# Seven copies of a chunk's fields in DRAM, read in 8 KB runs by 128 partitions at a time

## The chip, the cores and the metric

The kernel runs on one core of one Trainium2 chip. The metric is the device time of one execution in microseconds. The kernel before takes 2538.13 us, the median of three runs (2534.72 to 2543.24).

## The reference

2048 samples look up one row of 16 floats in each of 39 tables; the result is `e`, 2048 x 39 x 16. Three layers (a compressed interaction network) follow, and then a small tower:

```python
x0 = xk = e                                   # (2048, fields, 16)
for W, b in ((w0, b0), (w1, b1), (w2, b2)):   # W: (39, fk, 128), fk = 39, 64, 64
    z = relu(einsum('bhd,bkd,hks->bsd', x0, xk, W) + b)
    # layers 0 and 1: channels 0..63 are the next xk, 64..127 go to the output; layer 2: all go
logit = sum(concatenate(direct), axis=-1)     # over the 16 dims: (2048, 256)
h = concatenate([logit, dense_ctx])           # + 16
y = relu(relu(h @ W_top1) @ W_top2) @ W_top3  # 272 -> 512 -> 256 -> 1
```

All of it is float32. The work is in the einsum: each product of a field of `x0` and a channel of `xk`, times 128 weights.

## The kernel before

The batch is cut into 64 chunks of 32 samples. A chunk's activations are 512 columns (32 samples times 16 dims). A product tile is 128 partitions by 512 columns: VectorE multiplies `xk` (in PSUM, its 64 channels held twice, in both halves of the partitions) with a tile of `x0` that a DMA has laid out to match, and TensorE multiplies the result with 128 x 128 weights and accumulates in `acc`. Layers 1 and 2 have 20 such tiles (64 channels times 39 fields), layer 0 has 7 (`shifts`, pairs of fields, with `own` as the other operand). Two tiles are a group, one VectorE instruction (L599).

Precision is kept in two ways. Groups called whole multiply in full float32, two TensorE instructions a tile (L813). Split groups are cut into a high part (ScalarE, L697) and a low part, product minus high: GpSimd makes it for shared groups (L467), VectorE for own groups (L546, L549). TensorE then needs three faster instructions a tile (L821, L823, L837). The product ring `prod` holds 8 groups, the high ring 4.

The instruction lists of the engines are written out in a fixed order. A step of the loop runs the phases layer 0 of chunk c, layer 2 of chunk c - 1, layer 1 of chunk c; `Fori` repeats eight such steps seven times, with a section before (FIRST) and one after (LAST). `GROUPS` and `ORDER` give the order of VectorE's groups and of TensorE's parts. In layer 1 the group of tiles 18 and 19 comes eighth, and the reduction of `direct` over the dims (L560) right behind it.

The fields come to the tiles through DRAM. GpSimd adds table offsets to the ids (L460) and gathers one field for 128 samples with each indirect DMA (L450), 39 for a block of 4 chunks, three at most behind one low part. TensorE transposes a block (L760, two turns of four), ScalarE copies it to `x0_sb` (L629, which shares its memory with `h1` of the top layers), and SyncE stores it to `x0_dram` (L330). There a chunk has one spare row, 39 fields of 2 KB and the first 24 again. SyncE then loads from there, in this order for each step (`step_loads`): ids for a later block (L315, in two steps of eight), layer 0's data of the next chunk (`load_layer0`), tiles 12 to 19 of this chunk and 0 to 11 of the next (`load_x0`), and in every fourth step the store of a block. `load_layer0` waits first for the block's store when a new block begins (L358), then until `own_last` was copied (L362), then until the chunk's layer 0 products are done (L366).

An x0 load fills four tiles. Tile t has field 2t in partitions 0 to 63 and field 2t + 1 in 64 to 127. So a load is two DMAs over 64 partitions each (L383, L386), every field read by all 64 in a run of 2 KB, and a third for the last tile, which has field 38 in both halves (L389). The ring `x0_rep` holds 32 tiles; a load waits until layer 2 of an earlier chunk has used the slots (L380). VectorE waits for load k (`x0_loaded`) at its first use in layer 1.

The first block doesn't wait for 39 gathers over 128 samples: `first_ids` puts 4 x 10 fields of 32 samples on 128 partitions, and 10 gathers give one chunk. `turn_first`, `take_first_turned` and `store_first_x0` bring these to DRAM chunk by chunk. The top layers run once per pass of the loop on the chunks behind (L769 to L786, in `spare`).

The weights of a tile follow its fields (`tile_weights`, `pair_indices`), which the host prepares as inputs.

## Time and profile before

| what | value |
|---|---|
| median of 3 runs | 2538.13 us |
| profiled execution | 2548.28 us |
| its span | 2546.5 us |
| granted TensorE clock, mean | 0.987 |
| DMA packets, MB, rate | 295893, 507.69, 199 GB/s |
| queue of SyncE's DMAs, share of 16 engines | 82.0% |

The span is the time from the first to the last instruction; some 2 us lie around it. A granted clock of 1 is 2.4 GHz, of 0.5 it is 1.2 GHz. Engines are PE (TensorE), PEld (its weight load), DVE (VectorE), ACT (ScalarE), POOL (GpSimd) and SP (SyncE). The name behind an arrow in a wait is what ended it, inferred from semaphores: where an instruction waits for several, it is put down to the one that came last by the profile, and that can be wrong. A line such as L599 is the line of the kernel.

### The profile page before, as it was taken

Reading aid. Unit: us, or ns where it says so; the run is one execution under the profiler, and the core shown is the slowest. Engines: PE = TensorE matmul, PEld = TensorE weight load, DVE = VectorE, ACT = ScalarE, POOL = GpSimd, SP = SyncE. Lnnn points to the kernel's source line nnn. Section 1 sums busy time; section 2 is a strip of 40 time slices with the busy share of each in tenths; the row PEclk is TensorE's granted clock in tenths of the full one; section 3 lists DMA queues with packets and bytes.
Section 4 is the critical chain, followed back from the end, with each engine's and each line's share of the span. In section 5 each row is a group of like instructions: output and inputs, shape, how many; then the busy total and the mean of one; then the engine's idle time right before and its main releaser. Section 6 shows DMA issues by size and latency. Waiting matters only on the chain.

```text
span 2546.5 us, 31591 instructions
## 1 busy us (share of the span) xinstructions
PE 2432.9 (96%) x7748; PEld 1445.1 (57%) x7748; DVE 2124.7 (83%) x1994; ACT 1192.2 (47%) x1422; POOL 1932.9 (76%) x1208
## 2 busy tenths in 40 slices
PE   3899999999999999999999999999999999999998
PEld 1356555555555555555555556655566555566564
DVE  3689887898978988799887898888897888878993
ACT  1155454454444455445454554454544554444552
POOL 7588886887868878688877888878886887865652
PEclk9899999999999999999999999999999999999998
DMA  7889997988979989788887888969988789879980
GB/s 203 207 213 212 207 213 165 219 209 202 224 168 214 222 205 213 179 209 207 219 209 182 211 210 205 223 161 223 220 207 192 194 214 208 208 175 223 213 188 0
DMA packets 295893, 507.69 MB, mean 199 GB/s; under 512 B 39371, under 2 KB 57195, under 8 KB 295419
## 3 DMA queue, kind: packets, MB, share of 16 engines
q1 hardware_dynamic: 275659, 500.06, 82.0%
q0 software_dynamic: 20000, 5.16, 1.8%
q8 instruction: 82, 1.34, 0.2%
q14 instruction: 136, 1.11, 0.2%
q10 hardware_dynamic: 16, 0.01, 0.0%
HBM read 496.83 MB, written 8.27 MB: 198 GB/s over the span
## 4 chain that ended last, share of the span: by engine, by line
PE 40%; POOL 24%; issue 16%; DMA 7%; SPq 7%; DVE 4%; ACT 1%; POOLq 0%; DVEq 0%; ACTq 0%
PE acc L813 21%; POOL prod_lo L467 15%; POOL emb L450 9%; PE acc L837 6%; PE acc L823 5%; PE acc L821 5%; DVE prod L599 3%; DMA ids_sb<-ids 3%; DMA x_dram<-h 2%; DMA x_rep<-x_dram 2%; SPq L386 2%; SPq L383 1%; SPq L373 1%; SPq L369 1%; ACT prod_hi L697 1%
## 5 line engine op out<-in xcount | busy, mean ns | idle before, releaser
L467 POOL TENSOR_TENSOR prod_lo<-prod,prod_hi 128x1024 fp32r<-128x1024 f32 x562 | 1331.6, 2384 | 416.0 <-ACT prod_hi L697 409.6
L599 DVE TENSOR_TENSOR prod<-x,x_rep 128x1024 f32<-128x1024 f32 x1152 | 1336.8, 1216 | 171.6 <-PE acc L837 82.1
L813 PE MATMUL acc<-prod,w_whole 128*128 128x512 f32 x2944 | 1404.1, 597 | 1.4 <-DVE prod L599 0.9
L697 ACT CAST prod_hi<-prod 128x1024 fp32r<-128x1024 f32 x562 | 589.1, 1048 | 559.6 <-DVE prod L599 423.5
L813 PEld LDWEIGHTS acc<-prod,w_whole 128*128 128x128 f32 x2944 | 558.9, 191 | 426.3 <-issue 349.4
L837 PE MATMUL acc<-prod_lo,w_hi 128*128 128x512 f32 x1316 | 637.8, 554 | 40.5 <-POOL prod_lo L467 40.2
L450 POOL DMA_INDIRECT emb<-table,ids_sb x585 | 556.8, 952 | 137.9 <-issue 117.3
L821 PE MATMUL acc<-prod_hi,w_hi 128*128 128x512 f32 x1316 | 591.1, 449 | 30.0 <-ACT prod_hi L697 29.2
L823 PE MATMUL acc<-prod_hi,w_lo 128*128 128x512 f32 x1316 | 521.7, 396 | 0.0
L837 PEld LDWEIGHTS acc<-prod_lo,w_hi 128*128 128x128 f32 x1316 | 244.9, 189 | 298.5 <-issue 211.6
L821 PEld LDWEIGHTS acc<-prod_hi,w_hi 128*128 128x128 f32 x1316 | 248.0, 188 | 147.9 <-issue 58.2
L697 ACT CAST prod_hi<-own_prod 128x1024 fp32r<-128x1024 f32 x192 | 194.9, 1015 | 254.4 <-DVE own_prod L599 179.9
L823 PEld LDWEIGHTS acc<-prod_hi,w_lo 128*128 128x128 f32 x1316 | 248.8, 189 | 86.9 <-issue 36.3
L599 DVE TENSOR_TENSOR own_prod<-x,x_rep 128x1024 f32<-128x1024 f32 x128 | 157.0, 1227 | 131.9 <-DMA x_rep<-x_dram 96.3
L599 DVE TENSOR_TENSOR prod<-x,shifts 128x1024 f32<-128x1024 f32 (+1 forms) x192 | 194.5, 1040 | 4.5 <-DMA shifts<-x_dram 2.5
L656 ACT ACTIVATE direct<-acc,bias_sb 64x512 f32<-64x512 f32 (+1 forms) x192 | 131.3, 684 | 48.6 <-PE acc L813 36.6
L546 DVE TENSOR_TENSOR prod_lo<-own_prod,prod_hi 128x512 fp32r<-128x512 f32 x192 | 132.1, 688 | 12.2 <-ACT prod_hi L697 9.0
L634 ACT COPY x<-own_sb 128x512 f32<-128x512 f32 x64 | 37.7, 590 | 216.1 <-DVE prod L599 206.9
L549 DVE TENSOR_TENSOR prod_hi<-own_prod,prod_hi 64x512 fp32r<-64x512 f32 (+1 forms) x192 | 132.7, 691 | 2.6
L560 DVE TENSOR_REDUCE sums<-direct 128x64 f32<-128x1024 f32 x64 | 127.5, 1991 | 7.3 <-ACT direct L656 7.3
L651 ACT ACTIVATE x<-acc,bias_sb 64x512 f32<-64x512 f32 x128 | 83.1, 649 | 100.4 <-PE acc L813 98.1
L599 DVE TENSOR_TENSOR own_prod<-spare,shifts 128x1024 f32<-128x1024 f32 x64 | 78.3, 1224 | 45.6 <-PE acc L823 25.8
(46 smaller groups left out, 647.3 us busy)
## 6 DMA issues: line engine op xcount, KB each, us to landing
x_rep<-x_dram SPq DMA_DIRECT2D x576, 512.0 KB, 12.1
shifts<-x_dram SPq DMA_DIRECT2D x384, 256.0 KB, 3.7
x_rep<-x_dram SPq DMA_DIRECT2D x64, 384.0 KB, 10.3
own_last_sb<-x_dram SPq DMA_DIRECT2D x64, 256.0 KB
shifts<-x_dram SPq DMA_DIRECT2D x256, 64.0 KB
own_sb<-x_dram SPq DMA_DIRECT2D x64, 256.0 KB, 4.0
emb<-table,ids_sb POOLq DMA_INDIRECT x585
x_rep<-x_dram SPq DMA_DIRECT2D x64, 128.0 KB, 11.4
```

What stands on the lines that cost most here:

```text
L450: pool.indirect_dma_start(out=to, out_offset=None, in_=table, in_offset=bass.IndirectOffsetOnAxis(ap=rows.bitcast(u32), axis=0),).then_inc ...
L467: nc.gpsimd.tensor_tensor(prod_lo[:, p:p + 2, :], prod[:, p:p + 2, :], prod_hi[:, hi:hi + 2, :].bitcast(f32), ALU.subtract).then_inc(pool_ ...
L546: nc.vector.tensor_tensor(prod_lo[:, p, :], own_prod[:, 0, :], prod_hi[:, hi, :].bitcast(f32), ALU.subtract)
L549: nc.vector.tensor_tensor(prod_hi[at, hi + 1, :], own_prod[at, 1, :], prod_hi[at, hi + 1, :].bitcast(f32), ALU.subtract).then_inc(vector_l ...
L560: nc.vector.tensor_reduce(sums[:, :, at:at + SAMPLES], direct[:, rel % 2, :, :].rearrange("p w (d b) -> p w b d", d=DIM), AX.X, ALU.add).t ...
L599: nc.vector.tensor_tensor(to, x.unsqueeze(1).to_broadcast([128, n, COLS]), operand, ALU.mult).then_inc(prod_ready, 1)
L656: nc.scalar.activation(direct[at, p.chunk % 2, layer // 2, :], z[at, :], ACT.Relu, bias=b[at, :]).then_inc(phase_taken, 1)
L697: nc.scalar.copy(prod_hi[:, hi:hi + 2, :], src).then_inc(hi_ready, 1)
L813: last = nc.tensor.matmul(z, w_whole[:, k, :], prod[:, ring + i, :], start=first and i == 0, stop=final and i == len(g.tiles) - 1)
L821: nc.tensor.matmul(z, w_hi[:, k, :], prod_hi[:, hi + i, :], start=first and i == 0, stop=False)
L823: last = nc.tensor.matmul(z, w_lo[:, k, :], prod_hi[:, hi + i, :], start=False, stop=False)
L837: last = nc.tensor.matmul(z, w_hi[0:rows, k, :], moving, start=False, stop=final and i == len(g.tiles) - 1)
```

## The change

A chunk in DRAM now has its 39 fields seven times in a row, and field 0 once more: 274 rows of 2 KB. Partitions 8i to 8i + 7 of tile t hold field 17i + t (modulo 39) of this row. With 16 groups of 8 partitions each channel meets every field once: channel group i has fields 17i to 17i + 18 in the lower half and the 19 behind them in the upper, and the 39th (17i + 38) in tile 19, which has it in both halves. Successive tiles of a partition are then successive rows, and one DMA over 128 partitions fills four tiles (three at k = 4) with one run of 8 KB (6 KB) for each partition. Tile 19 has two DMAs over 64 partitions. The five main `shifts` tiles come the same way, in one DMA with runs of 10 KB, and one of the four `SHORT_0` loads is left out behind the first chunk. The weights' rows are permuted to match.

A store of a block is four DMAs, one for each chunk, whose source repeats each half field seven times, and one small DMA for the extra row. To make the source contiguous in the other order, columns within a half field are now sample-major (b, then q) instead of dim-major; ScalarE's copies and the reduction of `direct` follow.

The ids of a block are loaded further ahead: block 2 before the loop, the others at steps 4 and 8 of the pass instead of 2 and 6; the ids input has 128 rows of zeros more. The first block is turned and copied in the same layout as the later ones (eight transposes and two copies for each chunk, in `spare` and `x2`), the fourth turn comes later in TensorE's order, and each chunk's store is five DMAs. ScalarE waits for the store of `y` at the next `y` instead of at the end of a pass.

```diff
-
-AGAIN = 24
-X0_ROWS = 1 + FIELDS + AGAIN
+STRIDE, STRIDES = 17, 16
+
+REPEATS = 7
+X0_ROWS = REPEATS * FIELDS + 1
...
-FIRST_TURNS, FIRST_TURNS_AT = {0: 1, 3: 2, 6: 3}, {0: 1, 5: 2, 9: 3}
+FIRST_TURNS, FIRST_TURNS_AT = {0: 1, 3: 2, 8: 3}, {0: 1, 5: 2, 13: 3}
...
-        turned, first_turned = spare, spare[0:HALF_GATHERS * DIM, 1, :]
+        turned, first_turned = spare, [spare[0:2 * FIRST_GATHERS, 1, :], x2[0:2 * FIRST_GATHERS, :]]
...
-        STORES, FIRST_STORES = 2, 3
+        STORES, FIRST_STORES = 1 + PER_BLOCK, 5
...
+        def fields_from(chunk, field, outer, inner, n=1):
+
+            base = x0_dram[bass.ds(chunk, 1), field:1 + field, :]
+            return bass.AP(base.tensor, base.offset, [[outer[0] * COLS, outer[1]],
+                                                      [inner[0] * COLS, inner[1]], [1, n * COLS]])
+
+        def tiles_to(tensor, rows, at, n):
+            return tensor[rows, at:at + n, :].rearrange("p t c -> p (t c)")
...
-            sp.dma_start(ids_sb[:, 1, :], ids[ROWS:2 * ROWS, :]).then_inc(ids_loaded[1], 16)
+            for b in (1, 2):
+                sp.dma_start(ids_sb[:, b % 2, :], ids[b * ROWS:(b + 1) * ROWS, :]).then_inc(ids_loaded[b % 2], 16)
...
-                base = x0_dram[bass.ds(b * PER_BLOCK, 1), 1:2, :]
-                for row, fields in ((0, FIELDS), (FIELDS, AGAIN)):
-                    to = bass.AP(base.tensor, base.offset + row * COLS,
-                                 [[COLS // 2, 2 * fields], [X0_ROWS * COLS, PER_BLOCK], [1, COLS // 2]])
-                    sp.dma_start(to, x0_sb[0:2 * fields].rearrange("p (c n) -> p c n", c=PER_BLOCK)
+                base = x0_dram[bass.ds(b * PER_BLOCK, 1), 0:1, :]
+                chunks = x0_sb.rearrange("p (c n) -> p c n", c=PER_BLOCK)
+                for c in range(PER_BLOCK):
+                    to = bass.AP(base.tensor, base.offset + c * X0_ROWS * COLS,
+                                 [[COLS // 2, 2 * FIELDS], [FIELDS * COLS, REPEATS], [1, COLS // 2]])
+                    sp.dma_start(to, chunks[:, c:c + 1, :].to_broadcast([2 * FIELDS, REPEATS, COLS // 2])
                                  ).then_inc(x0_stored, 16)
+                to = bass.AP(base.tensor, base.offset + REPEATS * FIELDS * COLS,
+                             [[COLS // 2, 2], [X0_ROWS * COLS, PER_BLOCK], [1, COLS // 2]])
+                sp.dma_start(to, chunks[0:2]).then_inc(x0_stored, 16)
...
-                halves = first_x0_sb.rearrange("p c f g b -> p c (f g) b")
+                fours = first_x0_sb[c].rearrange("p (f n) -> p f n", f=4)
                 base = x0_dram[c:c + 1, 0:1, :]
-                for row, p, half, n in ((0, 0, 0, 8), (FIELDS + HALF_GATHERS, 0, 1, 4), (FIELDS + 1, DIM, 0, 1)):
-                    rows = HALF_GATHERS * DIM - p
+                for four in range(4):
+                    row, p = max(FIRST_GATHERS * four - 1, 0), 0 if four else 2
                     to = bass.AP(base.tensor, base.offset + row * COLS,
-                                 [[SAMPLES, rows], [HALF_GATHERS * COLS, n], [1, SAMPLES]])
-                    sp.dma_start(to, halves[p:, c, half:half + n, :]).then_inc(signal, 16)
+                                 [[COLS // 2, 2 * FIRST_GATHERS - p], [FIELDS * COLS, REPEATS], [1, COLS // 2]])
+                    sp.dma_start(to, fours[p:, four:four + 1, :].to_broadcast([2 * FIRST_GATHERS - p, REPEATS, COLS // 2])
+                                 ).then_inc(signal, 16)
+                to = bass.AP(base.tensor, base.offset + REPEATS * FIELDS * COLS, [[COLS // 2, 2], [1, COLS // 2]])
+                sp.dma_start(to, fours[2:4, 0, :]).then_inc(signal, 16)
...
-                for r in range(4):
+
+                for r in range(4 if section is FIRST and rel == 0 else 3):
                     sp.dma_start(shifts[32 * r:32 * (r + 1), SHORT_0, :],
                                  fields_from(c, 48, (1, 4), (1, 8))).then_inc(last_loaded, 16)
                 sp.dma_start(own_sb[:], fields_from(c, 0, (1, 32), (0, 4))).then_inc(own_loaded, 16)
-                for t in range(SHIFTS_0):
-                    sp.dma_start(shifts[:, t, :], fields_from(c, 4 * t, (1, 32), (1, 4))
-                                 ).then_inc(shifts_loaded[t // 2], 16)
+                sp.dma_start(tiles_to(shifts, slice(0, 128), 0, SHIFTS_0),
+                             fields_from(c, 0, (1, 32), (SHIFTS_0, 4), SHIFTS_0)).then_inc(shifts_loaded, 16)
...
-                sp.dma_start(x0_rep[0:KEPT, at:at + 4, :],
-                             fields_from(c, 8 * k, (0, KEPT), (2, 4))).then_inc(loaded, 16)
                 n = 3 if k == 4 else 4
-                sp.dma_start(x0_rep[KEPT:128, at:at + n, :],
-                             fields_from(c, 8 * k + 1, (0, KEPT), (2, n))).then_inc(loaded, 16)
+                sp.dma_start(tiles_to(x0_rep, slice(0, 128), at, n),
+                             fields_from(c, 4 * k, (STRIDE, STRIDES), (0, 128 // STRIDES), n)).then_inc(loaded, 16)
                 if k == 4:
-                    sp.dma_start(x0_rep[KEPT:128, at + 3, :],
-                                 fields_from(c, FIELDS - 1, (0, KEPT), (0, 1))).then_inc(loaded, 16)
+                    for half in range(2):
+                        sp.dma_start(x0_rep[KEPT * half:KEPT * (half + 1), at + 3, :],
+                                     fields_from(c, FIELDS - 1, (STRIDE, STRIDES // 2), (0, 128 // STRIDES))
+                                     ).then_inc(loaded, 16)
...
-                if section is LOOP and rel % PER_BLOCK == 2:
-
-                    r = rel // PER_BLOCK % 2
-                    load_ids(2 * j + 2 + r, r, gathered_in(r, j + 1))
+                if section is LOOP and rel == 4:
+                    load_ids(2 * j + 3, 1, gathered_in(1, j + 1))
+                if section is LOOP and rel == 8:
+
+                    load_ids(2 * j + 4, 0, gathered_in(0, j + 2))
...
-                    direct[:, rel % 2, :, :].rearrange("p w (d b) -> p w b d", d=DIM),
-                    AX.X, ALU.add).then_inc(reduced, 1)
+                    direct[:, rel % 2, :, :].rearrange("p w (h b q) -> p w b h q", h=2, q=DIM // 2),
+                    AX.XY, ALU.add).then_inc(reduced, 1)
...
-                                dve.wait_ge(last_loaded, 80 * (c + 1))
+                                dve.wait_ge(last_loaded, 64 * (c + 1) + 16)
                             else:
                                 if g.i == 1:
                                     dve.wait_ge(own_ready, c + 1)
-                                dve.wait_ge(shifts_loaded[g.tiles[0] // 2], 16 * n * (c + 1))
+                                    dve.wait_ge(shifts_loaded, 16 * (c + 1))
...
-                                dve.wait_ge(x0_loaded[p.chunk % 2][k], 16 * (3 if k == 4 else 2) * times)
+                                dve.wait_ge(x0_loaded[p.chunk % 2][k], 16 * (3 if k == 4 else 1) * times)
...
+                for g in range(TURNS):
+                    if c < PER_BLOCK - 1:
+                        act.wait_ge(first_turned_ready, TURNS * c + g + 1)
+                    else:
+                        act.wait_ge(turned_ready, g + 1)
+                    to = first_x0_sb[c].rearrange("p (f b q) -> p q f b", f=4, b=SAMPLES)[:, 4 * g:4 * (g + 1)]
+                    nc.scalar.copy(to, first_turned[g].rearrange("p (q f b) -> p q f b", q=4, f=4)
+                                   ).then_inc(first_turned_taken if c < PER_BLOCK - 1 else turned_taken, 1)
...
-                    to = x0_sb.rearrange("p (c q b) -> p q c b", c=PER_BLOCK, q=DIM // 2)[:, 4 * g:4 * (g + 1)]
-                    nc.scalar.copy(to, turned[0:2 * FIELDS, g, :].rearrange("p (q c b) -> p q c b", q=4, c=PER_BLOCK)
+                    to = x0_sb.rearrange("p (n q) -> p q n", q=DIM // 2)[:, 4 * g:4 * (g + 1), :]
+                    nc.scalar.copy(to, turned[0:2 * FIELDS, g, :].rearrange("p (q n) -> p q n", n=ROWS)
...
+                if section is FIRST and p.n == 1:
+
+                    act.wait_ge(turned_taken, TURNS)
...
+
+                act.wait_ge(y_stored, 16 * (t + 1))
...
-                act.wait_ge(y_stored, 16 * (j + 1))
...
-                    pe.wait_ge(first_turned_taken, c)
-                for g in range(2):
-                    at = c * FIRST_WIDTH + g * HALF_GATHERS * DIM
-                    last = nc.tensor.transpose(first_turned[:, g * ROWS:(g + 1) * ROWS],
-                                               emb[:, 0, at:at + HALF_GATHERS * DIM], eye_sb[:])
-                    if c == PER_BLOCK - 1:
-                        last.then_inc(turned_ready, 1)
-                if c < PER_BLOCK - 1:
-                    last.then_inc(first_turned_ready, 1)
+                    pe.wait_ge(first_turned_taken, TURNS * c)
+                by_dim = emb[:, 0, c * FIRST_WIDTH:(c + 1) * FIRST_WIDTH].rearrange("p (r q) -> p q r", q=DIM // 2)
+                for g in range(TURNS):
+                    for q in range(4):
+                        last = nc.tensor.transpose(first_turned[g][:, q * ROWS:(q + 1) * ROWS],
+                                                   by_dim[:, 4 * g + q, :], eye_sb[:])
+                    last.then_inc(first_turned_ready if c < PER_BLOCK - 1 else turned_ready, 1)
...
-            put(row, t, row // 4, 4 * t + row % 4)
+            put(row, t, row // 4, SHIFTS_0 * (row % 4) + t)
...
-    rows = w[2 * t * KEPT:2 * (t + 1) * KEPT]
-    return np.concatenate([rows, rows]) if t == SHORT_K else rows
+    p = np.arange(128)
+    i = p * STRIDES // 128
+    field = (STRIDE * (i % (STRIDES // 2)) + FIELDS - 1 if t == SHORT_K else STRIDE * i + t) % FIELDS
+    return w[field * KEPT + p % KEPT]
```

## Rows read from the trace of the kernel before

**Rows 1.** The page, part 1: busy us (share of the span) and instructions of each engine.

```profile
PE 2432.9 (96%) x7748; PEld 1445.1 (57%) x7748; DVE 2124.7 (83%) x1994; ACT 1192.2 (47%) x1422; POOL 1932.9 (76%) x1208
```

**Rows 2.** The page, parts 5 (line, busy, mean ns | idle) and 6 (us to landing).

```profile
L599 DVE TENSOR_TENSOR prod<-x,x_rep 128x1024 f32<-128x1024 f32 x1152 | 1336.8, 1216 | 171.6 <-PE acc L837 82.1
...
L560 DVE TENSOR_REDUCE sums<-direct 128x64 f32<-128x1024 f32 x64 | 127.5, 1991 | 7.3 <-ACT direct L656 7.3
...
shifts<-x_dram SPq DMA_DIRECT2D x384, 256.0 KB, 3.7
...
x_rep<-x_dram SPq DMA_DIRECT2D x64, 128.0 KB, 11.4
```

**Rows 3.** The chain that ended last, near the end: start us, us, what.

```profile
2385.07 1.72 PE acc L813 x4
...
2386.78 0.46 PE acc L837 x2
```

**Rows 4.** Stretches: from:to and length, then busy us, PEclk, DMA share, GB/s.

```profile
1122.00:1429.00 307.00, 300.43 (x971) 179.71 (x969) 264.13 (x249) 150.09 (x179) 244.54 (x153) 0.99 0.86 205
...
60.00:130.00 70.00, 54.61 (x124) 24.49 (x123) 43.82 (x42) 14.69 (x20) 37.00 (x39) 0.88 0.91 208
...
6.00:9.00 3.00, 0.00 (x0) 0.00 (x0) 0.00 (x0) 0.00 (x0) 2.39 (x3) 1.00 1.05 381
...
1080.00:1088.00 8.00, 8.00 (x29) 5.21 (x29) 7.61 (x7) 2.19 (x3) 7.35 (x5) 1.00 1.07 228
```

**Rows 5.** All instructions on `spare`: PE, PEld, DVE and ACT busy us, whole span.

```profile
0.00:2547.00 2547.00, 115.54 (x480) 76.71 (x480) 78.35 (x64) 77.55 (x154) 0.99 0.84 199
```

**Rows 6.** Waits of the whole kernel: us in total, times, longest us.

```profile
DVE own_prod L599 <- DMA x_rep<-x_dram: 96.3, 37, 4.6
...
DVE own_prod L599 <- PE acc L823: 44.3, 12, 5.2
...
DVE own_prod L599 <- PE acc L837: 19.0, 6, 5.5
```

**Rows 7.** TensorE's waits between 200 and 2495 us.

```profile
PE acc L837 <- POOL prod_lo L467: 36.6, 28, 2.5
...
PE acc L821 <- ACT prod_hi L697: 5.3, 15, 0.4
```

**Rows 8.** SyncE's own waits, whole kernel.

```profile
SPq L358 <- DMA x_dram<-h: 185.6, 15, 13.3
```

**Rows 9.** Timeline: start us, us, engine line op, shapes, count [idle before <-releaser].

```profile
1063.34 0.73 PE L837 MATMUL acc<-prod_lo,w_hi 128*128 128x512 f32 x2 [1.65 <-POOL prod_lo L467]
...
1137.93 0.73 PE L837 MATMUL acc<-prod_lo,w_hi 128*128 128x512 f32 x2 [0.99 <-POOL prod_lo L467]
...
1179.58 0.58 SPq L389 DMA_DIRECT2D x_rep<-x_dram  x1
...
1191.18 1.23 DVE L599 TENSOR_TENSOR own_prod<-x,x_rep 128x1024 f32<-128x1024 f32 x1 [2.68 <-PE acc L823]
...
1201.54 2.40 POOL L467 TENSOR_TENSOR prod_lo<-prod,prod_hi 128x1024 fp32r<-128x1024 f32 x1 [4.05 <-ACT prod_hi L697]
...
1204.69 0.25 POOL L460 TENSOR_TENSOR ids_sb<-ids_sb,row_sb 128x39 int32<-128x39 int32 x1 [0.75 <-DMA ids_sb<-ids]
...
1211.64 0.74 PE L837 MATMUL acc<-prod_lo,w_hi 128*128 128x512 f32 x2 [1.84 <-POOL prod_lo L467]
...
1213.33 3.38 PE L813 MATMUL acc<-prod,w_whole 128*128 128x512 f32 x4
...
1216.55 1.04 PE L760 MATMUL spare<-eye_sb,emb 128*78 128x128 f32 x8
```

**Rows 10.** Instructions that touch `x_dram`: count and ns min/median/max, first and last start.

```profile
L330 SPq DMA_DIRECT2D x_dram<-h x30: 359/2440/5697, 152.1 to 2308.6; - x30
```

**Rows 11.** VectorE's waits in the first 200 us.

```profile
DVE prod L599 <- DMA x_rep<-x_dram: 19.5, 4, 13.4
...
DVE own_prod L599 <- DMA x_rep<-x_dram: 6.9, 2, 3.5
```

More of the change, by code:

```diff
@@ L234, in build @@
         x0_sb = h1[0:2 * FIELDS].rearrange("p a b -> p (a b)")
-        first_x0_sb = h1[0:HALF_GATHERS * DIM].rearrange("p c (f g b) -> p c f g b", f=4, g=2)
+        first_x0_sb = [h1[32 * c:32 * c + 2 * FIRST_GATHERS].rearrange("p a b -> p (a b)") for c in range(PER_BLOCK)]
         h2 = sb("h2", [128, TOP2 // 128, TOP_ROWS])
@@ L267, in build @@
         own_loaded, own_last_loaded = sem("own_loaded"), sem("own_last_loaded")
-        shifts_loaded = [sem(f"shifts_loaded{r}") for r in range(3)]
+        shifts_loaded = sem("shifts_loaded")
         last_loaded = sem("last_loaded")
@@ L294, in gathered_in, with used @@
             return 16 * FIELDS * n if r == 1 else FIRST_ROWS + 16 * FIELDS * (n - 1)
+        def fields_from(chunk, field, outer, inner, n=1):
[4 more added lines that the diff above has]
+            return tensor[rows, at:at + n, :].rearrange("p t c -> p (t c)")
+        def used(section, j, rel, tiles):
+            groups = section.find(2, rel).groups
+            return Counts(section, j).groups + max(g.n for g in groups if set(g.tiles) & set(tiles)) + 1
         block = ctx.enter_context(nc.Block())
@@ L315, in load_ids @@
                 sp.dma_start(ids_sb[:, r, :], ids[bass.ds(b * ROWS, ROWS), :]).then_inc(ids_loaded[r], 16)
-            def fields_from(chunk, field, outer, inner):
-                base = x0_dram[bass.ds(chunk, 1), 1 + field:2 + field, :]
-                return bass.AP(base.tensor, base.offset, [[outer[0] * COLS, outer[1]],
-                                                          [inner[0] * COLS, inner[1]], [1, COLS]])
             def store_x0(b):
@@ L724, in _ @@
             take_first_turned(0)
+            act.sem_inc(y_stored, 16)
             copy_own_last(0)
@@ L735, in _ @@
             store_y(LOOPS)
-            act.wait_ge(y_stored, 16 * (LOOPS + 1))
+            act.wait_ge(y_stored, 16 * (LOOPS + 2))
         @block.tensor
```

16 lines of the change are left out of this document (2 added, 14 removed).

## The prediction, made before the changed kernel was run

> **What bounds the kernel now.** I read the page first, then the chain of waits, then the waits of each engine, then stretches and the timeline.
>
> TensorE is busy 96% of the span [rows 1], but matmul spans overlap, so I count its floor instead. In undisturbed pieces of the chain four instructions of L813 take 1.72 us and two of L837 take 0.46 us [rows 3]: 0.43 and 0.23 us each. The code gives, per chunk, 23 unsplit tiles of two instructions each (46 of L813's kind) and 10 + 29 + 29 = 68 single-pass ones: 46 x 0.43 + 68 x 0.23 = 35.4 us. Times 64 is 2266 us; the top layers and transposes, all that TensorE does on `spare`, add at most 116 us [rows 5]. The floor is 2266 to 2382 us, so of a span of 2546.5 us at most some 165 to 280 us can be won by anything that leaves the matmuls alone, start and tail included. In one pass of the loop (8 chunks) the floor is 283 + at most 14 = 297 us and the pass takes 307 us [rows 4]: at least 10 us lost per pass, seven passes.
>
> What makes TensorE wait in the loop is almost only GpSimd's low part: 36.6 us in 28 waits, and 5.3 us for ScalarE's high part [rows 7]. Both are fed by VectorE, and VectorE stands still for transfers: 96.3 us in 37 waits ahead of the products of tiles 18 and 19 [rows 6]. The rows that put 44.3 and 19.0 us of the same instruction down to TensorE I read as the same wait: the product at 1191.18 stood 2.68 us "for L823" [rows 9], TensorE had just been running without a break, and the last of its three transfers was issued at 1179.58 [rows 9] with 11.4 us as the median to landing [rows 2], which gives 1191.0. Nearly every chunk then waits 2 to 4 us for its x0 load number 4.
>
> Those loads are late because the DMA engines are full. While x0 loads run alone, they are busy throughout (share 1.07) at 228 GB/s, or 213 GB/s of full time; while the weights were loaded, also over 128 partitions but in runs of 8 and 10 KB, they made 381 GB/s at share 1.05, or 363 [rows 4]. A chunk's x0 tiles are 128 x 20 x 2 KB = 5.24 MB: 24.6 us of a chunk's 38.
>
> **The change part by part.** *x0 loads.* Eleven DMAs of 2 KB runs, each over 64 partitions, become seven, of which five move runs of 8 or 6 KB over 128 partitions. At 363 GB/s 5.24 MB take 14.4 us. From below the gain is nothing (if the slow rate comes from many partitions reading one field, which stays eightfold), from above it is the whole 10.2 us a chunk. I take the upper end, since the weights' row has the same run length and partitions.
>
> The Trainium skill has a rule for it: SBUF — State Buffer, section "Door 1: The DMA port swizzle", says that a transfer's rate goes by the number of 16 ports that its partitions reach, and 64 partitions reach half of them. Taken alone (half of 363) it would make the old loads 29 us and not 24.6, so the row shows the loss smaller than the rule does; either way the new load reaches all ports, and the sum is the same.
>
> *Layer 0 loads.* Ten DMAs for `shifts` become five, the five main tiles in one of 10 KB runs. One semaphore instead of three makes the first product wait for all five tiles. In the loop they are issued a chunk ahead, so this is hidden by a chunk of other products; at the very first chunk it costs 1 to 2 us.
>
> *Stores.* Seven copies: four DMAs of 78 x 7 runs of 1 KB and a small one, 2192 runs a block instead of 504, 2.2 MB instead of 0.5. The two old ones issue in 2.4 us each (median, up to 5.7) [rows 10]. By bytes at 213 GB/s the new ones move in 10.5 us; by the old issue time per run (2 x 2.4 us for 504) they take 21 us. SyncE now waits 185.6 us in 15 waits, 12.4 each, for these stores [rows 8], because they queue behind a chunk's x0 loads. With that queue nearly gone, 10 to 21 us stand against 12.4 and the issue, some 17; behind this wait stand the next chunk's layer 0 and x0 loads, and these then land in about 4 us (14.4 / 5 of data, and no less than the 3.7 us of a short `shifts` load [rows 2]) instead of 12. So I price it at nothing; if it ends at 21 us it eats the slack of one chunk in four, and no more.
>
> In a sentence apart: the Trainium skill, DMA: Bandwidth & Descriptors, section on why a DMA increments by 16, lets a copy use the largest number up to 16 that divides both sides' outer dimension, so 78 half fields go on 13 engines, and its estimate from the 10.5 us is 13.
>
> *Ids.* They are loaded a block ahead, so GpSimd's 0.75 us before 1204.69 [rows 9] and its like go.
>
> *Column order.* ScalarE's copy out of PSUM now writes with a stride of 8 elements (between nothing and double; ScalarE is idle half the time, and it is not in front of a product), and the reduction of `direct` reads runs of 8 neighbours instead of a stride of 32. It takes 1991 ns for 1024 elements where a product of 1024 takes 1216 [rows 2]. Bounds are 1.2 and 2.0 us, and doubled if the second reduced axis hurts; I take 1.5. It stands between tile 18's product and layer 0's first ones, which feed GpSimd.
>
> *First block.* Each of four turns has 8 transposes instead of 2 and two copies, each store 5 DMAs instead of 3: 24 transposes of 0.13 us (eight take 1.04 us [rows 9]) are 3 us for TensorE, and the first chunk's data come 2 us later. `y_stored` is waited for a pass later: between nothing and 1 us a pass, and I take nothing, since ScalarE has two copies to do behind the 1 KB store.
>
> **The sum.** In the loop: take the stall at 1211.64. VectorE was late by 2.68 us at 1191.18, GpSimd then stood 4.05 us until 1201.54, found the ids late, issued three gathers, and TensorE idled 1.84 us and ran the four instructions of L813 at 1213.33 in 3.38 us, where the chain has 1.72 for four [rows 3], as at the lower of its two clock levels, some 1.5 lost after the overlap of spans: 3.3 us in all [rows 9]. With VectorE and ids on time all of it goes. The stall of 0.99 us at 1137.93 also follows a late product. The one at 1063.34 (1.65 us) does not: there ScalarE comes out of the top layers and round the loop, and GpSimd has its three gathers; seven of these, 11.6 us, stay. The others give (36.6 - 11.6) / 7 = 3.6 us a pass, the high part 5.3 / 7 = 0.8, the lower clock after the long stall 1.5: 5.9 us, times 7 = 41 us.
>
> At the start VectorE waits 26.4 us for x0 loads [rows 11]: one wait of 13.4 us and one of 3.4 us in chunk 1, and 9.6 us in chunk 0, where TensorE runs at 0.88 of its clock between 60 and 130 us [rows 4]. The big one comes from SyncE being held by stores that crawl behind loads. I take 26.4 less 3 for transposes, 2 for the later first chunk, and 3 for GpSimd, which has the second block's gathers ahead of its first low parts: 18 us. The tail gives 1 us by the reduction.
>
> 41 + 18 + 1 = 60 us. The profiled execution took 2548.3 us (span 2546.5), 0.4% over the median of 2538.1, so 2488 scaled by 2538.1 / 2548.3 gives **2478 us**. DMA share should fall from 0.87 to about 0.6.
>
> **The rivals.** *GpSimd is its own limit* (0.22): low parts of 2.4 us and gathers leave TensorE's waits for it where they are although VectorE is early. For it: it is the releaser of 36.6 us. Against: it stood idle 4.05 us before the worst one. Then start and high part alone: 18 + 6 + 1 = 25, 2513 us. *All stalls but the tail's go* (0.10): 10 to 13 a pass and 22 at the start, about 100: 2440 to 2450. *The loads aren't faster* (0.06): many readers of one row set the rate, the 10.2 us aren't won; ids and a lighter SyncE give 5 to 8 us, 2532. *Slower* (0.06): the same rate, and the stores' 1688 more runs of 1 KB, 1.7 MB at 213 GB/s = 8 us a block, go straight into the last x0 load, 16 times 8 = 128 us of VectorE waiting, of which as much reaches TensorE as now (some 41 of 159.6), plus 5 at the start: +39, 2577 us. It decides from the point where x0 loads run below 232 GB/s (5.24 MB in 24.6 less the stores' 2 us a chunk). The rest (0.56) is the forecast, with its own range 2462 to 2500.
>
> **Chances.** About 0.3% (8 us) is what a measurement of this kernel can tell from no change. Faster 0.87, same 0.06, slower 0.07. The range runs from 2448 to 2522 us: from nearly all stalls gone to GpSimd as its own limit with some loss at the start.
>
> **What would show it.** Right: x0 loads land 3 to 5 us after issue; VectorE's waits for `x_rep` fall from 121 us to under 15 and turn into waits for TensorE; about 380 GB/s at full share; no 13 us wait near 114 us; the reduction under 2 us. Wrong: `x_rep` rows still at 10 us; SyncE waiting over 20 us per store with VectorE waits behind it; or VectorE on time and GpSimd's 36.6 us unchanged.

## The result: slower by 4.6%, and the profile after

The changed kernel takes 2652.8 us (median of 4 runs, 2647.4 to 2662.5), the kernel before 2536.9 us beside it. The ratio is 1.046, with a 95% interval of 1.042 to 1.049. The prediction said 2478 us, faster.

The page of the changed kernel: busy time, SyncE's DMA queue, the chain by engine, the reduction's neighbours, and the DMA issues with their median time to landing.

```profile
span 2648.3 us, 30291 instructions
...
PE 2455.7 (93%) x7772; PEld 1453.6 (55%) x7772; DVE 2073.7 (78%) x1994; ACT 1215.1 (46%) x1426; POOL 1931.4 (73%) x1208
...
q1 hardware_dynamic: 140626, 523.56, 78.4%
...
POOL 35%; issue 25%; PE 22%; DMA 7%; SPq 5%; DVE 4%; ACT 1%; POOLq 0%; DVEq 0%; ACTq 0%
...
x_rep<-x_dram SPq DMA_DIRECT2D x256, 1024.0 KB, 21.3
shifts<-x_dram SPq DMA_DIRECT2D x64, 1280.0 KB, 10.0
```

Packets of SyncE's queue were halved (275659 before), and its time was not: 82.0% of 2546.5 us is 2088 us of all 16 engines before, 78.4% of 2648.3 is 2076 after. An x0 load of 1 MB lands 21.3 us after its issue. Stretches of the changed kernel, in the columns of [rows 4], the first two with hardly anything but x0 loads in flight:

```profile
1080.00:1088.00 8.00, 8.00 (x28) 4.90 (x26) 7.79 (x8) 3.23 (x6) 3.53 (x3) 1.00 1.05 213
...
1205.00:1213.00 8.00, 8.00 (x27) 4.89 (x26) 7.96 (x8) 2.10 (x2) 7.38 (x5) 1.00 1.01 224
...
1160.00:1480.00 320.00, 302.02 (x963) 178.95 (x962) 255.62 (x247) 150.46 (x178) 241.60 (x152) 0.98 0.81 204
...
6.00:9.00 3.00, 0.00 (x0) 0.00 (x0) 0.00 (x0) 0.00 (x0) 2.39 (x3) 1.00 1.05 366
```

This is the first thing to see. The weights' load still makes 366 GB/s; the x0 loads, now also in 8 KB runs over 128 partitions, make 213 / 1.05 = 203 to 224 / 1.01 = 222 GB/s of full time, where the old ones made 213 [rows 4]. The engines are busy throughout, and slow.

What waits for that, over the whole kernel (us in total, times, longest):

```profile
DVE own_prod L613 <- DMA x_rep<-x_dram: 187.3, 47, 6.0
...
PE acc L839 <- ACT prod_hi L716: 117.2, 45, 17.3
...
DVE prod L613 <- DMA x_rep<-x_dram: 109.1, 19, 10.0
```

VectorE waited 96.3 us for `own_prod` before [rows 6], with 63.3 more that I read as the same wait. Now it is 187.3, and 109.1 for `prod`; a new chain, load to VectorE to ScalarE's high part to TensorE, costs TensorE most. Every fourth chunk, behind a block's store, it looks like this (timeline, lines of SyncE, VectorE and TensorE):

```profile
1121.08 5.31 SPq L402 DMA_DIRECT2D x_rep<-x_dram  x3
1126.77 22.19 SPq L342 DMA_DIRECT2D x_dram<-h  x4
1149.14 1.30 SPq L346 DMA_DIRECT2D x_dram<-h  x1
1156.71 0.58 SPq L381 DMA_DIRECT2D own_last_sb<-x_dram  x1
1157.54 0.55 SPq L385 DMA_DIRECT2D shifts<-x_dram  x1
...
1162.35 1.93 SPq L402 DMA_DIRECT2D x_rep<-x_dram  x2
1164.49 2.52 SPq L406 DMA_DIRECT2D x_rep<-x_dram  x2
...
1146.50 1.82 DVE L613 TENSOR_TENSOR prod<-x,shifts 128x1024 f32<-128x1024 f32 x2
...
1176.92 1.22 DVE L613 TENSOR_TENSOR prod<-x,x_rep 128x1024 f32<-128x1024 f32 x1 [6.80 <-DMA x_rep<-x_dram]
1183.14 1.23 DVE L613 TENSOR_TENSOR own_prod<-x,x_rep 128x1024 f32<-128x1024 f32 x1 [5.00 <-DMA x_rep<-x_dram]
1184.29 1.21 DVE L574 TENSOR_REDUCE sums<-direct 128x64 f32<-128x1024 f32 x1
...
1185.55 0.80 PE L839 MATMUL acc<-prod_hi,w_hi 128*128 128x512 f32 x1 [5.01 <-ACT prod_hi L716]
```

SyncE stands 22 us in the four store DMAs. The last layer 0 product, which the next chunk's `shifts` load (L385) waits for, has ended at 1148.3 (1146.50 + 1.82), and the load is issued at 1157.5, 9 us later. Loads 3 and 4 are issued by 1167; VectorE needs load 3 at 1170.1 and gets it at 1176.9, and the halves of tile 19 at 1183.1. TensorE runs dry for 5 us.

The pass of the loop can be read from one line that TensorE runs once a pass (second top layer), here before, after, and in the 32-row version of the experiments below:

```profile
417.80 3.61 PE L779 MATMUL spare<-h,top_sb 128*128 128x256 f32 x16
727.89 3.61 PE L779 MATMUL spare<-h,top_sb 128*128 128x256 f32 x16
...
1342.35 3.61 PE L779 MATMUL spare<-h,top_sb 128*128 128x256 f32 x16
```

```profile
439.67 3.61 PE L797 MATMUL spare<-h,top_sb 128*128 128x256 f32 x16
764.86 3.61 PE L797 MATMUL spare<-h,top_sb 128*128 128x256 f32 x16
...
1414.23 3.61 PE L797 MATMUL spare<-h,top_sb 128*128 128x256 f32 x16
```

```profile
401.81 3.61 PE L797 MATMUL spare<-h,top_sb 128*128 128x256 f32 x16
701.24 3.61 PE L797 MATMUL spare<-h,top_sb 128*128 128x256 f32 x16
...
1299.03 3.61 PE L797 MATMUL spare<-h,top_sb 128*128 128x256 f32 x16
```

A pass takes 308.2 us before (mean of three), 324.9 after, 299.1 in the 32-row version. In the two profiled executions the change loses 22 us up to the first of these marks and 80 us behind it.

### The profile page after: what moved, and what is told of

Same layout as the page of the kernel before. It is cut to its first block, busy times and chain, and to the rows that moved or that the text cites. A ratio compares the mean times of both kernels' runs of the same rounds, so it can differ in the third digit from the quotient of the medians.

```text
span 2648.3 us, 30291 instructions
## 1 busy us (share of the span) xinstructions
PE 2455.7 (93%) x7772; PEld 1453.6 (55%) x7772; DVE 2073.7 (78%) x1994; ACT 1215.1 (46%) x1426; POOL 1931.4 (73%) x1208
## 3 DMA queue, kind: packets, MB, share of 16 engines
q1 hardware_dynamic: 140626, 523.56, 78.4%
q14 instruction: 123, 1.01, 0.1%
## 4 chain that ended last, share of the span: by engine, by line
POOL 35%; issue 25%; PE 22%; DMA 7%; SPq 5%; DVE 4%; ACT 1%; POOLq 0%; DVEq 0%; ACTq 0%
POOL prod_lo L481 23%; POOL emb L464 12%; PE acc L831 11%; DMA x_rep<-x_dram 4%; PE acc L855 3%; PE acc L839 3%; SPq L342 3%; PE acc L841 3%; DVE prod L613 2%; DMA x_dram<-h 2%; ACT prod_hi L716 1%; DVE own_prod L613 1%; PE spare L789 1%; SPq L388 1%; PE spare L787 1%
## 5 line engine op out<-in xcount | busy, mean ns | idle before, releaser
L613 DVE TENSOR_TENSOR prod<-x,x_rep 128x1024 f32<-128x1024 f32 x1152 | 1335.9, 1215 | 232.4 <-DMA x_rep<-x_dram 109.1
L855 PE MATMUL acc<-prod_lo,w_hi 128*128 128x512 f32 x1316 | 646.0, 560 | 34.1 <-POOL prod_lo L481 34.0
L613 DVE TENSOR_TENSOR own_prod<-x,x_rep 128x1024 f32<-128x1024 f32 x128 | 157.0, 1227 | 218.6 <-DMA x_rep<-x_dram 187.3
L668 ACT ACTIVATE x<-acc,bias_sb 64x512 f32<-64x512 f32 x128 | 83.1, 649 | 100.8 <-PE acc L831 98.4
L669 ACT ACTIVATE x<-acc,bias_sb 64x512 f32<-64x512 f32 x128 | 83.5, 653 | 1.6
## 6 DMA issues: line engine op xcount, KB each, us to landing
x_rep<-x_dram SPq DMA_DIRECT2D x256, 1024.0 KB, 21.3
```

What stands on the lines that cost most here:

```text
L613: nc.vector.tensor_tensor(to, x.unsqueeze(1).to_broadcast([128, n, COLS]), operand, ALU.mult).then_inc(prod_ready, 1)
L669: nc.scalar.activation(x[KEPT:128, :], z[kept, :], ACT.Relu, bias=b[kept, :]).then_inc(ready, 1)
L855: last = nc.tensor.matmul(z, w_hi[0:rows, k, :], moving, start=False, stop=final and i == len(g.tiles) - 1)
```

## The experiments

The question was why loads of the same run length and partitions as the weights' are at half their rate. The theories: many readers of one row (the rival "the loads aren't faster"), or the way in which the source is split. The source of an x0 load is written as (row step, rows outermost), (row step, readers): 16 x 8 in the change. Each of the first four kernels changes only this argument, in the five wide loads of a chunk; it then multiplies other fields than the reference's.

```diff
-fields_from(c, 4 * k, (17, 16), (0, 8), n)    # the change
+fields_from(c, 4 * k, (2, 128), (0, 1), n)    # r_each_own_row
+fields_from(c, 4 * k, (16, 16), (1, 8), n)    # r_16x8_apart
+fields_from(c, 4 * k, (8, 32), (0, 4), n)     # r_32x4_same
+fields_from(c, 4 * k, (0, 128), (0, 1), n)    # r_all_same
```

**r_each_own_row**: 

> The changed kernel, but in the main x0 load partition p starts at row 2p + 4k, so that no two partitions read the same run (wrong fields, same bytes, same destination, outermost source dimension 128). If the slow rate comes from eight partitions reading one run (theory readers) or from the outermost source dimension of 16 (theory split), the load runs at the weights' rate: over 350 GB/s at full share, DMA share about 0.6, VectorE's waits for x_rep under 60 us, about 2490 us. If neither (for instance any load of that length beside running engines is slow), it stays near 2650 us.

**r_16x8_apart**: 

> The changed kernel, but partitions 8i + r of the main x0 load start at row 16i + r + 4k: still 16 outer times 8 inner, but no run read twice as a whole (wrong fields). Theory readers: fast, about 2490 us, share 0.6. Theory split (16 outer gives each DMA engine eight neighbouring partitions and two engines to one port): slow, share 0.8 and 2640 to 2660 us.

**r_32x4_same**: 

> The changed kernel, but 32 groups of 4 partitions read rows 8i + 4k: four readers of each run, outermost dimension 32 as in the shifts loads (wrong fields). Theory split: fast, about 2490 us. Theory readers: between, 2540 to 2620 us.

**r_all_same**: 

> The changed kernel, but all 128 partitions of the main x0 load read the one run at row 4k (outermost dimension 128, step 0; wrong fields). Theory split: fast, about 2490 us. Theory readers: slowest of the four, at or above 2650 us.

| kernel | us | ratio to before, 95% interval | x0 load lands, us | queue's share |
|---|---|---|---|---|
| the change, 16 x 8 | 2652.8 | 1.046 [1.042, 1.049] | 21.3 | 78.4% |
| 16 x 8, each starts at its own row | 2641.7 | 1.038 [1.035, 1.041] | 20.5 | 78.5% |
| 32 x 4, four share a row | 2468.4 | 0.969 [0.967, 0.972] | 10.7 | 60.1% |
| 128 x 1, each starts at its own row | 2472.1 | 0.971 [0.968, 0.974] | 10.4 | 59.5% |
| 128 x 1, all read one row | 2471.5 | 0.971 [0.968, 0.974] | 10.5 | 59.7% |

Readers don't matter: a run is four rows long, so in the last line of the table each row is read by 128 partitions and in the line before it by two, and the times are equal. The split does: 16 outermost rows are slow whoever reads them, 32 and 128 are fast. 60.1% of 2467.3 us is 1483 us of the engines, 593 less than the change's 2076, or 9.3 us a chunk.

Two more splits and one that only looks like 16 x 8 followed:

```diff
+fields_from(c, 4 * k, (16, 8), (0, 16), n)    # r_8x16
+fields_from(c, 4 * k, (4, 64), (0, 2), n)     # r_64x2
+fields_from(c, 4 * k, (8, 16), (1, 8), n)     # r_16x8_line: 128 rows in a line
```

**r_8x16**: 

> The changed kernel with 8 outermost source rows, 16 readers each (8 DMA engines at most would serve it if engines are dealt by outermost rows; other fields than the reference's). If the fewer rows the slower: x0 loads land in 30 us or more, and the kernel takes 2800 to 3300 us. If 16 is a bad number by itself: 2465 to 2660, nothing slower than 16.

**r_64x2**: 

> The changed kernel with 64 outermost source rows, 2 readers each (other fields than the reference's). Every theory that has 32 and 128 fast says 2465 to 2475; a theory by which 32 is special says slower than 2500.

**r_16x8_line**: 

> The changed kernel with the source of the five wide x0 loads at row 8i + t + j for i in 0..15, j in 0..7: 16 x 8 in writing, but 128 addresses one row apart, as 128 outermost rows would read (other fields than the reference's). If the count of outermost rows as written sets the rate: 2640 to 2655, x0 loads landing in 20 us. If the addresses do, or if the two dimensions are joined to one of 128 on the way to the chip: 2465 to 2475. I hold the first slightly likelier.

Eight rows: 2851.8 us, ratio 1.122 [1.106, 1.138]. Sixty-four: 2468.6, 0.971 [0.965, 0.977]. The line: 2469.4, 0.972 [0.966, 0.977]. So 8 is slower than 16, and from 32 on there is nothing more to win. The line missed the likelier of my two expectations. Its two dimensions can be joined to one of 128 rows, those of `r_16x8_apart` can't. SyncE's issue time bears this out (instructions on `x_dram`, ns min/median/max; `r_each_own_row`, `r_16x8_line`, the change):

```profile
L402 SPq DMA_DIRECT2D x_rep<-x_dram x320: 327/339/1437, 37.0 to 2393.9; - x160
```

```profile
L402 SPq DMA_DIRECT2D x_rep<-x_dram x320: 327/339/1137, 37.4 to 2395.8; - x160
```

```profile
L402 SPq DMA_DIRECT2D x_rep<-x_dram x320: 536/570/1612, 38.0 to 2578.1; - x160
```

The line is issued in 339 ns like the source with one dimension of 128, and the sources with two that can't be joined take 538 ns and more. So 16 in the source text isn't enough; the rows as they are left after joining count. With eight rows half of the engines stand still (two stretches of this kernel):

```profile
1080.00:1088.00 8.00, 3.43 (x12) 1.82 (x10) 0.43 (x1) 0.00 (x0) 1.07 (x2) 0.87 0.52 140
...
310.00:318.00 8.00, 8.00 (x28) 4.91 (x27) 5.14 (x6) 1.61 (x2) 6.26 (x4) 1.00 0.55 212
```

Share 0.52 and 0.55, against 1.05 with sixteen rows; that half of them are idle is read from the share. By full share the eight-row loads aren't the slower ones: 140 / 0.52 = 269 and 212 / 0.55 = 385 GB/s, against 203 to 222 with sixteen rows. Half of the engines move about what all sixteen move there. The Trainium skill, DMA: Bandwidth & Descriptors, section "Why a DMA increments its semaphore by 16 and not by 1", says that a copy runs on the largest number of engines up to 16 that divides the slowest dimension of both sides. For 8 rows the trace agrees; for 16 all engines work, as by that rule, and the rate is still 203 to 222 GB/s; by that rule alone it would be that of 32 rows.

**Half the partitions.** The old loads were slow too, with 2 KB runs over 64 partitions. In `b_128` the kernel before keeps its runs and its bytes, but each load is one DMA over 128 partitions (the upper half multiplies the wrong fields):

```diff
-sp.dma_start(x0_rep[0:KEPT, at:at + 4, :], fields_from(c, 8 * k, (0, KEPT), (2, 4)))
-sp.dma_start(x0_rep[KEPT:128, at:at + n, :], fields_from(c, 8 * k + 1, (0, KEPT), (2, n)))
...
+sp.dma_start(x0_rep[:, at:at + 4, :], fields_from(c, 8 * k, (0, 128), (2, 4)))
```

**b_128**: 

> The kernel before with one change: each x0 load is one DMA over 128 partitions (step 0, four runs of 2 KB, the same fields in both halves, so the upper half has the wrong ones) instead of two or three over 64. If 64 partitions were what made the old loads slow, they run at over 330 GB/s and the time falls to 2460 to 2490 us with the run length unchanged. If runs of 2 KB were, nothing changes: 2530 to 2550 us.

2472.1 us, 0.972 [0.970, 0.975]. Its page has

```profile
q1 hardware_dynamic: 269515, 500.03, 65.3%
...
x_rep<-x_dram SPq DMA_DIRECT2D x320, 1024.0 KB, 11.4
```

and a stretch with hardly anything but x0 loads in flight

```profile
1130.00:1138.00 8.00, 8.00 (x28) 5.07 (x28) 7.92 (x9) 2.77 (x4) 7.16 (x5) 1.00 0.98 314
```

With nearly as many packets as before the whole gain in time is there, so runs of 2 KB don't stand in its way. The number of DMAs changed with their width (five a chunk in place of eleven), and this run doesn't separate the two. The engines' time falls from 2088 to 65.3% of 2469.9, 1613 us; with 128 rows in runs of 8 KB (`r_each_own_row`) it is 59.5% of 2469.7, 1469 us. So longer runs do make the engines' work shorter, and the kernel no longer gains by it. The rule that the prediction weighed (the Trainium skill, SBUF — State Buffer, "Door 1: The DMA port swizzle") agrees in kind with this: in runs of 2 KB 213 GB/s over 64 partitions against 314 / 0.98 = 320 over 128, two thirds and not half.

**A version with 32 rows.** With 32 outermost rows all pairs of fields and channels can still be covered: field 11i + t for partitions 4i to 4i + 3, 9 copies and 9 rows more in DRAM.

```diff
-STRIDE, STRIDES = 17, 16
-REPEATS = 7
-X0_ROWS = REPEATS * FIELDS + 1
+STRIDE, STRIDES = 11, 32
+REPEATS, MORE = 9, 9
+X0_ROWS = REPEATS * FIELDS + MORE
```

**a_32x4_right**: 

> A complete version of the fast reading: 32 groups of 4 partitions, group i holds field 11i + t (11 * 16 = 20 modulo 39, so the upper half has the 19 fields that the lower lacks, and tile 19 has field 11i + 19 in both halves), for which DRAM has the fields nine times and nine more. Theory split: x0 loads at the weights' rate, 2460 to 2490 us in spite of 2880 runs of a store for each block, faster than before by 2 to 3.5%. If the stores of ten copies weigh (they are what the wrong-field runs did not have to pay in full), 2500 to 2550 us.

2473.9 us (4 runs), 0.973 [0.970, 0.975]: faster than both kernels. Its page and two of its stretches:

```profile
PE 2401.7 (97%) x7772; PEld 1445.5 (58%) x7772; DVE 2068.8 (84%) x1994; ACT 1214.0 (49%) x1426; POOL 1934.3 (78%) x1208
...
q1 hardware_dynamic: 152791, 534.84, 60.1%
...
PE 82%; issue 8%; POOL 8%; DVE 1%; ACT 1%; POOLq 0%; DMA 0%; SPq 0%; DVEq 0%; ACTq 0%
...
x_rep<-x_dram SPq DMA_DIRECT2D x256, 1024.0 KB, 10.0
```

```profile
1070.00:1078.00 8.00, 8.00 (x26) 4.72 (x26) 7.97 (x8) 2.39 (x3) 6.98 (x6) 1.00 1.03 380
...
1160.00:1480.00 320.00, 318.36 (x1046) 193.64 (x1045) 275.56 (x266) 165.06 (x194) 262.63 (x164) 1.00 0.64 228
```

x0 loads at 380 GB/s (369 of full share), TensorE busy 318.4 of 320 us, and a chain that is TensorE for 82%.

**Why worse than before at the same rate?** Three kernels with the slow split. `k4_one_load` makes the last load one DMA, without the two halves of tile 19; it starts one row earlier, so that it stays inside the chunk, and its tiles repeat a field. `s_two_copies` stores two copies instead of seven, with readers one field apart (other fields). `both_slow` does both.

```diff
 # k4_one_load
-n = 3 if k == 4 else 4
-if k == 4: for half in range(2): sp.dma_start(x0_rep[KEPT * half:KEPT * (half + 1), at + 3, :], ...)
+n = 4      # the load starts at row min(4 * k, 15)
 # s_two_copies
-STRIDE, STRIDES = 17, 16
-REPEATS = 7
+STRIDE, STRIDES = 1, 16
+REPEATS = 2
```

**k4_one_load**: 

> The changed kernel with the slow 16 x 8 loads, but load 4 is one DMA of four tiles over 128 partitions instead of three tiles and two halves of tile 19 over 64 partitions each (the wrong field in tile 19). Theory halves (the halves, with an outermost source dimension of 8, run on half of the engines and land 2 to 3 us late in every chunk): 2560 to 2600 us. Theory stores (the loss against before is in every fourth chunk, where SyncE is held by the store): 2625 to 2650 us.

**s_two_copies**: 

> The changed kernel with the slow 16 x 8 loads, but group i reads row i + t and DRAM holds two copies instead of seven (wrong fields): a store has 624 runs of 1 KB for its 4 chunks instead of 2184. Theory stores: the holds of SyncE of about 22 us in every fourth chunk shrink to about 6, and 60 to 100 of the 105 us over the kernel before go: 2545 to 2590 us. Theory halves: 2625 to 2650 us.

**both_slow**: 

> The changed kernel (outermost source dimension of 16) with both halves of the tile-19 load gone (load 4 is one DMA of 8 KB for all 128 partitions, its tile 19 repeats a field, so the output differs) and two copies of the fields stored in place of seven, neighbouring readers one field apart. Each of the two edits alone took about 60 us off. If the two losses are separate ones that stand one after the other, both together give 2650 - 2 x 60 = 2525 to 2550, about the kernel before. If they are one and the same stall seen twice (the last x0 load too late, whichever way it is brought forward), both together give no more than one of them: 2570 to 2595. If the slow read is all that is left and costs nothing once nothing lies on top of it: 2480.

| kernel | us | ratio to before | VectorE waits for x0: `own_prod`, `prod` |
|---|---|---|---|
| the change | 2652.8 | 1.046 [1.042, 1.049] | 187.3, 109.1 |
| halves gone | 2591.5 | 1.019 [1.016, 1.022] | 108.4, 95.0 |
| two copies | 2594.1 | 1.020 [1.014, 1.026] | 211.8, 37.0 |
| both | 2505.7 | 0.984 [0.980, 0.989] | 86.3, 15.3 |

By the ratios (times about 2540 us) the halves are worth 2.7%, 68 us, and the stores 2.6%, 65 us, and each takes away its own wait: the halves that of `own_prod`, the stores that of `prod` behind a block. Together they are worth 6.2%, 156 us, more than I expected and some 23 more than the sum. That excess isn't clear of the intervals of the four kernels; that one delay pushes the next chunk's loads into the other is a guess. The stores' issue (ns min/median/max) in the change, in `s_two_copies` and in the 32-row version:

```profile
L342 SPq DMA_DIRECT2D x_dram<-h x60: 321/3193/16007, 149.7 to 2422.6; - x60
```

```profile
L342 SPq DMA_DIRECT2D x_dram<-h x60: 312/360/3245, 147.1 to 2338.8; - x60
```

```profile
L342 SPq DMA_DIRECT2D x_dram<-h x60: 341/3200/6593, 137.9 to 2239.4; - x60
```

At the median one of these DMAs holds SyncE for 3.2 us whether the x0 loads in front of it are slow or fast; only the longest holds come with slow loads. Summed over the timeline, SyncE spends 21.6 us a block in its five store DMAs in the change, 14.9 in the 32-row version and 9.0 in `s_two_copies`, there mostly in the small fifth one (L346, 6.0 us at the median). What this spares shows where a block begins: in the loop the first `shifts` load of a new block is issued 7 to 10 us after the product that it waits for in the change, 1.5 to 5 us after it in `s_two_copies`, and 2 to 4 us in the kernel before.

**The same two where loads are fast**, with `fast_two_copies` (32 x 4, step 1; other fields) and `a_one_load` (the 32-row version without halves; repeats a field):

**fast_two_copies**: 

> The version with 32 outer rows (2473.9) with two copies stored in place of nine; its halves stay. If the stores cost time of their own (they are 60 us in the slow form), this is 40 to 60 us faster: 2415 to 2435. If they only cost where the reads are slow, it is 2465 to 2474, the same. Only where neighbouring readers that share a row are slow does it get worse.

**a_one_load**: 

> The version with 32 outer rows, with the halves of tile 19 gone: the last x0 load is one DMA for 128 partitions (its tile 19 repeats a field, so the output differs). If the halves have a price of their own (62 us in the slow form), 2415 to 2430. If they cost only where the load before them is slow, since TensorE is 97% busy: 2465 to 2474.

2467.1 us, 0.969 [0.965, 0.973], and 2473.6 us, 0.973 [0.967, 0.979], beside 0.973 [0.970, 0.975] of the 32-row version. By the times that is 7 us (0.3%) for seven copies less, at the edge of what can be told, and nothing for the halves. `r_32x4_same`, at 2468.4 us, even kept the halves with 8 outermost rows. Of the 65 and 68 us on top of slow loads next to nothing is left on top of fast ones.

**The smaller edits**, undone one at a time in the 32-row version: the reduction in its old order (it adds other elements then), and the ids at their old steps.

```diff
-direct[...].rearrange("p w (h b q) -> p w b h q", h=2, q=DIM // 2), AX.XY, ALU.add
+direct[...].rearrange("p w (d b) -> p w b d", d=DIM), AX.X, ALU.add      # a_old_reduce
-if section is LOOP and rel == 4: ... if section is LOOP and rel == 8: ...
+if section is LOOP and rel % PER_BLOCK == 2: ...                         # a_old_ids
```

**a_old_reduce**: 

> The version with 32 outer rows, but VectorE's reduction of each chunk's first sums reads its gathered rows as before, one element in 32, in one pass over the strided axis, and the columns stay in the new order (so the sums it forms are of other elements: output differs). Each reduction should take 1.99 us again in place of 1.2, 112 of them, 0.8 x 112 = 88 us of VectorE. If VectorE's time is on the path where the reduction stands, the kernel takes up to 88 us longer (2560); if the reduction's excess is taken up by VectorE's idle time ahead of TensorE, as PE is 97% busy, it is 2474 to 2485. I hold 2474 to 2485.

**a_old_ids**: 

> The version with 32 outer rows, with the ids of the blocks loaded at steps 2 and 6 of the loop's pass as before, not at 4 and 8. The wait for the gathers then stands earlier in SyncE's queue, ahead of the loads of layer 0. My prediction gave the move 0.75 us. If it is worth nothing or that: 2473 to 2476. If SyncE's wait for the gathers held the x0 loads back, as it does in the kernel before, 2 to 6 us for each of some 28 blocks where no cover is left: up to 2500.

2478.6 us, 0.973 [0.970, 0.976], and 2472.7 us, 0.971 [0.968, 0.974]. Neither can be told from the 32-row version. The reduction itself is slower again in its trace (64 of them, not the 112 of my expectation):

```profile
engine op xcount: duration ns min/median/max, first and last start us, forms
L574 DVE TENSOR_REDUCE sums<-direct x64: 1865/2004/2048, 115.6 to 2453.6; 128x64 f32<-128x1024 f32 x64
```

In the changed kernel it takes 1209 ns, so 64 x 0.8 = 51 us of VectorE are hidden by its idle time.

## Why the prediction was wrong, step by step

**What bounds the kernel: right.** TensorE's floor with transfers late in front of VectorE. Where x0 loads are fast, TensorE's waits for GpSimd in the loop fall from 36.6 [rows 7] to 9.9 us, where I kept 11.6 for the top layers' passes. This is the only wait of TensorE that is left in the 32-row version between 200 and 2420 us:

```profile
PE acc L855 <- POOL prod_lo L481: 9.9, 6, 1.7
```

**x0 loads at 363 GB/s: the step that failed.** They ran at 203 to 222, and the engines' time fell by 12 us (2088 to 2076), 0.2 us a chunk where the sum has 10.2. I bounded the gain by nothing and 10.2 us a chunk and took the upper end "since the weights' row has the same run length and partitions". The source's shape is the property that I didn't compare. The weights' source has 128 rows; the change's has 16 with 8 readers, and that alone keeps it at its old rate. The lower end was the measured one, and for another reason than the one I named: `r_all_same` rules out the readers. With 32 rows the gain is 9.5 us a chunk (2088 less the 1483 us of `r_32x4_same`, by 64).

**Stores at nothing: conditional, and its condition fell with that step.** I wrote that the queue is "nearly gone" when they come. With fast loads seven copies less are worth 7 us; with slow loads the stores cost 65 us. I had two estimates of their time, 10.5 by bytes and 21 by issue, against the 17 us that SyncE spent on the old ones. Issue and the wait for their landing behind it (L342, L346, L376; in the kernel before L330, L358; summed over the timeline) come to 27 us a block in the change, 21 in the 32-row version and 17.5 before.

**Tile 19's halves: not priced at all.** "Eleven DMAs become seven" counted two DMAs over 64 partitions as a part of the wide load. In the slow form these two cost 68 us, as much as the stores. Their source has 8 outermost rows each, the number at which half of the engines stand still above; that this is why they come late is argued from `r_8x16`, since none of the runs changed their shape alone. On top of fast loads they cost nothing in either shape (`r_32x4_same`, `a_one_load`).

**Reduction: right in kind.** 1.21 us, the lower bound; I took 1.5. **Ids:** nothing measurable, where I had 0.75 us for each. **First block and start:** with fast loads the first mark moves from 417.8 to 401.8 us, 16 us where I had 18 and a part of the first pass besides; in the change it moves to 439.7. **Loop and tail:** a pass gets 9.1 us shorter in the 32-row version where I had 5.9, and 57 us are won behind the first mark, more than my 42 for all of the loop and the tail. The sum under the failed assumption, 2478 us, stands 4 us from the 2473.9 of the 32-row version, and that is in part luck: the start was sized too large and the loop too small, and between the two profiled executions the gain is 73 us for my 60. The path was right, and tied to a rate that this change doesn't reach.

**The signs:** VectorE's waits for `x_rep` do fall under 15 us where loads are fast (7.2 in the 32-row version), but its loads still take 10.0 us to land, three or more being issued at once. I had named 3 to 5 us as the sign of being right and 10 us as one of being wrong: by these bounds fast loads would have counted as slow. In the change it was 21.3 us.

**The rivals.** "Slower" (2577 us, chance 0.06) had the right place: unchanged rate, stores going straight into the last x0 load. It decides below 232 GB/s, and 203 to 222 were measured. Its size was too small, 39 us for stores that cost 65, and the halves weren't in it. The chance was too small as well: I had one row for the fast rate, with run length and partitions in common and nothing else compared, and should have given the lower end much more than 0.12. "The loads aren't faster" (2532) had the rate right and no stall for stores. GpSimd isn't its own limit: its 36.6 us fell to 9.9.

**What stays open.** All 16 engines are busy with 16 outermost rows and yet move little more than half. Which partitions the engines write at the same time would be my guess, as 64 partitions also gave 213 GB/s; no run here separates it. Two loads of 256 KB a chunk for layer 0 (`own_last_sb`, and the last tile of `shifts`) have sources of 16 outermost rows in every version; what they would gain wasn't tried.

## What to carry to other kernels

Before a transfer is priced from a row of another, compare all of its shape: bytes, run length, partitions, and the dimensions of the source that are left when those that can be joined are, the outermost one above all. In loads to 128 partitions like these give the source 32 or more outermost rows, even if several partitions then read the same row, and move large tiles in one DMA over all 128 partitions. Where the DMA engines are nearly full, small extra transfers in front of a late load can be dear (65 and 68 us here); where a third of their time was free, they cost next to nothing. And ask before the run which sign would tell the rate itself: GB/s at full share did; the time to landing had my bounds wrong.

## What the runs showed of the hardware

- A load to 128 partitions from DRAM, runs of 8 KB: source of 8 outermost rows, 140 to 212 GB/s at share 0.52 to 0.55; of 16, 203 to 222 GB/s at full share; of 32, 380 GB/s at share 1.03. 64 and 128 rows take the same time as 32.
- All 128 partitions reading the same rows cost this kernel nothing (2471.5 us against 2472.1 where each starts at its own).
- With loads over 128 partitions the kernel takes the same time with runs of 2 KB and of 8 KB (`b_128` 0.972, `r_each_own_row` 0.971), though the engines are busy for 1613 and 1469 us. In runs of 2 KB 64 partitions at a time made 213 GB/s of full share, 128 made 320.
- SyncE issues an x0 load in 339 ns when its source is one dimension or can be joined to one, in 538 to 643 ns (medians) when it has two. A store of 78 x 7 runs of 1 KB or of 78 x 9 holds it for 3.2 us at the median behind x0 loads.
- VectorE's reduction of 128 x 1024 elements takes 1.99 us with a stride of 32 elements, 1.21 us over runs of 8.
